# Four shared-expert tiles instead of three at the join of attention and experts, and a new order around it

### What does this kernel compute?

```python
def rope(x):                       # [B, S, N, H], pairs of H are rotated
    x1, x2 = x[..., 0::2], x[..., 1::2]
    return interleave(x1 * cos - x2 * sin, x2 * cos + x1 * sin)

def attention(x, wq, wk, wv, wo):  # x [8, 256, 256], 16 heads of 128
    q, k, v = x @ wq, x @ wk, x @ wv
    logits = (rope(q) / sqrt(128)) @ rope(k).T          # causal mask
    return softmax(logits) @ v @ wo

def moe(x, gate_w, w1, w3, w2, sw1, sw3, sw2):          # 2048 tokens of 256
    scores = softmax(x @ gate_w.T)                      # 8 experts
    topk_w, topk_idx = top_k(scores, 2); topk_w /= topk_w.sum()
    y_all = silu(x @ w1[e]) * (x @ w3[e]) @ w2[e]       # inner width 176
    y = sum(topk_w * y_all[topk_idx])
    shared = silu(x @ sw1) * (x @ sw3) @ sw2            # inner width 352
    return y + shared

x = x + attention(layernorm(x), ...)
x = x + moe(layernorm(x), ...)
```

### What does the change do?

A fourth shared tile (`S1` from 3 to 4) begins in the last heads. Its rows have a slot at the upper end of the `lo` weights, whose last group is used up by then. Its first up-product stands on TensorE before the output of the last head, its second after the two transposes `turn_s(0)` and `turn_s(1)`, which now precede the first expert tile's transpose. In the last heads the output of head 14 comes before the attention of head 15, the sum of the last head's rotation on VectorE comes after the probabilities of head 12, and the split of the first shared tile's rows comes ahead of head 11's. The residual and its statistics on VectorE come ahead of the first expert tile instead of within the loop. The loop at the end has 12 tiles instead of 13. The diff in full:

```diff
@@ -45,7 +45,7 @@
 REGION = B * S + P
 XROWS = E * REGION + E * P
 
-S1 = 3
+S1 = 4
 
 SEQS = 7
 NF = (TOP * SEQS * S - E * (P - 1) + P - 1) // P
@@ -173,7 +173,8 @@
         rows_at = results_at + (YSLOTS - 4) * D
         assert rows_at + DC * P <= NSTAGE * CH
         xs_slot = [t.rearrange("p (c s) -> p c s", c=DC)
-                   for t in (stage_all[:, rows_at:rows_at + DC * P], cosn[:, :], sinn[:, :], work[:, 0:DC * P])]
+                   for t in (stage_all[:, rows_at:rows_at + DC * P], cosn[:, :], sinn[:, :], whl[1][:, G * GE - DC * P:G * GE].bitcast(F32))]
+        assert max(ends) + SB * D <= G * GE - DC * P
         xs_t = [t[:, :].rearrange("p (a c s) -> p a c s", a=2, c=DC) for t in xnt_all]
 
         acts_s = work[:, 1024:1024 + 2 * SI].rearrange("p (a m) -> p a m", a=2)
@@ -226,7 +227,7 @@
         p_total = [bank[a][:, ST * E:ST * E + E] for a in (3, 4, 7)]
 
         def p_us(t, u):
-            return bank[((0, 1), (2, 3), (4, 5))[t][u] if t < S1 else 1 - u]
+            return bank[((0, 1), (2, 3), (4, 5), (0, 1))[t][u] if t < S1 else 1 - u]
         p_ue = [bank[0], bank[1]]
         p_as = [cut(2, P), cut(3, P)]
         p_yy = [bank[4], bank[5]]
@@ -598,6 +599,7 @@
                     sp.wait_ge(rope_mul, B * N)
                     rows_in(1)
                     rows_in(2)
+                    rows_in(3)
                 if g == 0:
                     part_in(0, 0, d0, ups_in)
                 else:
@@ -823,9 +825,10 @@
                 finished(13)
                 probs(15)
                 up_s(2, 0)
+                finished(14)
                 attended(15)
-                finished(14)
                 up_s(2, 1)
+                up_s(3, 0)
                 finished(15)
 
             def turn_rows(n, a):
@@ -866,6 +869,8 @@
                         pe.wait_ge(v_hi, B * 2 * G)
                     elif t == 2:
                         pe.wait_ge(max_done[1], B * N)
+                    elif t == 3:
+                        pe.wait_ge(sil_s_done, 1)
                     elif t == S1:
                         pe.wait_ge(acts_e_done, NJ - 1)
                     else:
@@ -876,6 +881,8 @@
                     pe.wait_ge(max_done[1], B * N - 1)
                 elif t == 2:
                     pe.wait_ge(pt_lo, B * N)
+                elif t == 3:
+                    pe.wait_ge(acts_s_done, 1)
                 elif t == S1:
                     pe.wait_ge(acts_e_done, NJ)
                 else:
@@ -889,6 +896,10 @@
                 pe.wait_ge(acts_s_done, t + 1)
                 if t == 0:
                     pe.wait_ge(sil_s_done, 2)
+                if t == 2:
+                    pe.wait_ge(as_lo, 1)
+                if t == 3:
+                    pe.wait_ge(as_lo, 2)
                 if t == S1:
                     pe.wait_ge(ae_lo, NJ)
                 for k in range(SB):
@@ -899,10 +910,10 @@
             def down_s(t):
                 pe.wait_ge(as_lo, t + 1)
                 if t == 0:
-                    pe.wait_ge(sil_s_done, S1)
+                    pe.wait_ge(sil_s_done, 3)
                     pe.wait_ge(downs_in, 64)
                 if t == 1:
-                    pe.wait_ge(acts_s_done, S1)
+                    pe.wait_ge(acts_s_done, 3)
                 if t == S1:
                     pe.wait_ge(ye_cp, NJ)
                 elif t > 1:
@@ -924,9 +935,9 @@
             def up_e(j, e):
                 pe.wait_ge(xe_lo, j + 1)
                 if j == 0:
-                    pe.wait_ge(sil_s_done, 1)
+                    pe.wait_ge(sil_s_done, S1)
                 if j == 1:
-                    pe.wait_ge(acts_s_done, 1)
+                    pe.wait_ge(acts_s_done, S1)
                 if j >= 2:
                     pe.wait_ge(acts_e_done, j - 1)
                 for c in range(DC):
@@ -992,17 +1003,18 @@
 
 
             closing()
+            turn_s(0)
+            turn_s(1)
             pe.wait_ge(first_plan_done, 2)
             e = {}
             for j in range(2):
                 e[j] = tile_expert(j)
+            up_s(3, 1)
             turn_x(0)
-            turn_s(0)
-            turn_s(1)
+            down_s(0)
+            turn_s(2)
             pe.wait_ge(experts_in, 16 * (2 * G - 1))
             up_e(0, e[0])
-            down_s(0)
-            turn_s(2)
             down_s(1)
             for j in range(NJ):
                 if j + 1 < NJ:
@@ -1010,7 +1022,9 @@
                 if j > 0:
                     up_e(j, e[j])
                 if j == 0:
-                    down_s(2)
+                    turn_s(3)
+                if j < 2:
+                    down_s(2 + j)
                 if j == TURN:
                     pe.wait_ge(resid_done, B)
                     turn_rows(B, 2)
@@ -1133,9 +1147,7 @@
                         rope_cosines((h + 4) % N)
                         rope_sines((h + 4) % N)
                     if h == 11 and b is LAST:
-                        dve.wait_ge(rope_mul, B * N)
-                        dve.wait_ge(rope_add, B * N - 1)
-                        rope_sum(nc.vector, N - 1)
+                        rows_low(0)
                     if h == 11 and b is not LAST:
                         xnt_low(b + 1)
                     if h % 4 == 1 and (b is not LAST or h < 12):
@@ -1170,8 +1182,6 @@
                             norm_mv(b + 1)
                         if h == 9:
                             norm_x(b + 1)
-                    elif h == 11:
-                        rows_low(0)
                     for n in split_now(b, h):
                         if lo_by(n) == 0:
                             split_lo(n)
@@ -1195,6 +1205,9 @@
                     att_lo(h)
 
                 probs_then_inverse(12)
+                dve.wait_ge(rope_mul, B * N)
+                dve.wait_ge(rope_add, B * N - 1)
+                rope_sum(nc.vector, N - 1)
                 biggest(14)
                 plan_tiles(0, 0)
                 attended(12)
@@ -1211,6 +1224,7 @@
                 plan_tiles(0, 5)
                 plan_tiles(0, 6)
                 attended(14)
+                rows_low(3)
                 probs_then_inverse(15)
                 nc.vector.memset(acts_e[:, :, I:], 0.0)
                 mult_s(0)
@@ -1443,26 +1457,29 @@
 
 
             closing()
-            low_x(0)
+            residual(LAST)
+            rows_stats(B, LAST)
+            rows_mv(B)
             low_s(0)
             mult_s(2)
             low_s(1)
+            mult_s(3)
+            low_x(0)
+            low_s(2)
+            add_s(0)
             mult_e(0)
-            add_s(0)
-            low_s(2)
+            add_s(1)
             for j in range(NJ):
                 if j + 1 < NJ:
                     low_x(j + 1)
+                if j == 0:
+                    low_s(3)
                 if j in (NJ - 4, NJ - 2):
                     rows_low(S1 + (j - NJ + 4) // 2)
-                if j == 0:
-                    residual(LAST)
-                    rows_stats(B, LAST)
-                    rows_mv(B)
-                else:
+                if j > 0:
                     mult_e(j)
                 if j < 2:
-                    add_s(j + 1)
+                    add_s(j + 2)
                 if j >= 1:
                     low_e(j - 1)
                 if j == TURN - 1:
@@ -1556,13 +1573,13 @@
                         exps(j0 + h + 2, (h + 2) % N)
                     if h == 11 and b is not LAST:
                         xnt_high(b + 1)
+                    if b is LAST and h == 11:
+                        rows_high(0)
                     if h % 2 == 1 and (b is not LAST or h < 12):
                         act.wait_ge(v_ps, b * 8 + 3 + h // 2)
                         values_hi((2 + h // 2) % 8)
                     act.wait_ge(o_ps, j0 + h + 1)
                     nc.scalar.copy(att[h % 2][0][:, :], p_o[:, h % 2, :]).then_inc(o_hi, 1)
-                    if b is LAST and h == 11:
-                        rows_high(0)
                     if b is not FIRST:
                         if h + soon == 4:
                             rows_turned(b, soon)
@@ -1592,9 +1609,9 @@
                     nc.scalar.copy(att[h % 2][0][:, :], p_o[:, h % 2, :]).then_inc(o_hi, 1)
 
                 probs_high(12)
+                scaled_by(13)
                 act.wait_ge(rope_add, j0 + 16)
                 qkt_high(15)
-                scaled_by(13)
                 exps(j0 + 14, 14)
                 attended(12)
                 rows_high(1)
@@ -1606,6 +1623,7 @@
                 probs_high(14)
                 scaled_by(15)
                 attended(14)
+                rows_high(3)
                 probs_high(15)
                 silu_s(0)
                 attended(15)
@@ -1630,8 +1648,8 @@
 
             def silu_s(t):
                 act.wait_ge(us_ps, 2 * t + 1)
-                if t == 2:
-                    act.wait_ge(as_ps, 1)
+                if t in (2, 3):
+                    act.wait_ge(as_ps, t - 1)
```

(7 more changed lines are left out.)

### What did one profiled run look like?

The page is one execution under the profiler, slowest core; times in us unless marked ns, Lnnn a source line. Parts: engine busy times, 40 slices in busy tenths (PEclk is TensorE's granted clock), DMA queues, the critical chain, the costliest instruction groups (busy, mean ns, idle before and its releaser), DMA issues.

```text
span 732.9 us, 16431 instructions
## 1 busy us (share of the span) xinstructions
PE 716.5 (98%) x5465; PEld 688.7 (94%) x5465; DVE 617.1 (84%) x1773; ACT 527.2 (72%) x1664; POOL 506.8 (69%) x531
## 2 busy tenths in 40 slices
PE   5999999999999999999999999999999989999998
PEld 5999999999999999999999989999999989999997
DVE  6888899989898989898989888989898857866567
ACT  5887777777777777677777776777777755666564
POOL 4997477787778777877787777777866614544554
PEclk9999999999999999999999999999999999999999
DMA  6654104321432133113312330121454363344292
GB/s 204 175 183 153 76 31 139 114 85 35 137 114 84 47 129 133 65 60 127 136 49 71 127 117 31 53 84 54 172 196 161 123 241 114 115 125 136 97 313 83
DMA packets 51211, 85.91 MB, mean 117 GB/s; under 512 B 8632, under 2 KB 43416, under 8 KB 49528
## 3 DMA queue, kind: packets, MB, share of 16 engines
q1 hardware_dynamic: 47080, 73.44, 30.2%
q0 software_dynamic: 4048, 11.42, 4.4%
HBM read 60.12 MB, written 44.59 MB: 143 GB/s over the span
## 4 chain that ended last, share of the span: by engine, by line
PE 70%; DVE 11%; POOL 10%; DMA 4%; issue 4%; ACT 1%; SPq 0%; POOLq 0%; DVEq 0%; ACTq 0%
PE bank L657 52%; POOL work L485 4%; PE bank L707 4%; DVE work L1084 4%; DMA rows_by_expert<-xn,slot 3%; POOL qkt_lo L1760 3%; PE bank L697 3%; PE bank L716 3%; DVE work L1077 2%; PE bank L921 1%; PE bank L940 1%; DVE work L1093 1%; PE bank L843 1%; POOL rows_by_expert L1892 1%; PE bank L699 1%
## 5 line engine op out<-in xcount | busy, mean ns | idle before, releaser
L485 POOL TENSOR_TENSOR work<-work 128x512 f32<-128x512 f32 x127 | 165.0, 1299 | 52.0 <-DVE work L1084 49.5
L1760 POOL TENSOR_TENSOR qkt_lo<-work,qkt_hi 128x512 fp32r<-128x512 f32 x112 | 145.0, 1294 | 71.9 <-ACT qkt_hi L1522 71.9
L1084 DVE TENSOR_TENSOR work<-bank,sinn 64x512 f32<-64x512 f32 x256 | 176.2, 688 | 3.4
L657 PE MATMUL bank<-xnt_hi,w_lo 128*128 128x256 f32 x512 | 149.0, 291 | 1.6 <-DVE xnt_lo L1115 0.9
L657 PE MATMUL bank<-xnt_hi,w_hi 128*128 128x256 f32 x512 | 145.6, 284 | 0.0
L657 PE MATMUL bank<-xnt_lo,w_hi 128*128 128x256 f32 x512 | 145.6, 284 | 0.0
L1522 ACT CAST qkt_hi<-work 128x512 fp32r<-128x512 f32 x112 | 69.6, 621 | 85.2 <-POOL work L485 84.9
L1529 ACT ACTIVATE work<-work,bias 128x128 f32<-128x128 f32 (+1 forms) x256 | 112.7, 441 | 0.4 <-DVE bias L1093 0.4
L1077 DVE TENSOR_TENSOR work<-bank,cosn 128x512 f32<-128x512 f32 x128 | 88.0, 687 | 21.0 <-PE bank L657 20.1
L657 PEld LDWEIGHTS bank<-xnt_hi,w_lo 128*128 128x128 f32 x512 | 98.6, 193 | 2.6 <-DVE xnt_lo L1409 1.1
L657 PEld LDWEIGHTS bank<-xnt_hi,w_hi 128*128 128x128 f32 x512 | 99.0, 193 | 0.4
(11 more groups left out here) (202 smaller groups left out, 2130.5 us busy)
## 6 DMA issues: line engine op xcount, KB each, us to landing
rows_by_expert<-in_zero_t SPq DMA_DIRECT2D x17, 1028.0 KB
weights_split<-stage SPq DMA_DIRECT2D x40, 176.0 KB, 2.1
w_lo<-weights_split SPq DMA_DIRECT2D x4, 1408.0 KB, 9.8
w_lo<-results_by_token SPq DMA_DIRECT2D x16, 256.0 KB, 4.9
w_lo<-rows_by_expert SPq DMA_DIRECT2D x24, 128.5 KB, 2.3
w_hi<-weights_split SPq DMA_DIRECT2D x2, 1536.0 KB, 6.8
stage<-in_L_ffn_w SPq DMA_DIRECT2D x32, 88.0 KB, 2.1
weights_split<-stage SPq DMA_DIRECT2D x20, 128.0 KB, 1.8
```

What stands on the lines that cost most here:

```text
L485: eng.tensor_tensor(roped[:, a], rope_cos[:, a], rope_sin[:, a], ALU.add).then_inc(rope_add, 1)
L657: mm = pe.matmul(out, lhs[a], rhs[b], start=start and n == 0, stop=stop and n == 2, skip_group_check=more)
L1084: op = nc.vector.tensor_tensor(rope_sin[lo:lo + 64, a], p_qk[a][hi:hi + 64, :, :], sn, ALU.mult)
L1760: nc.gpsimd.tensor_tensor(qkt[a][1][:, :, :], roped[:, a], qkt[a][0][:, :, :], ALU.subtract).then_inc(qkt_lo, 1)
```

### How long did it take before?

| what | value |
|---|---|
| time, median of 3 runs | 733.61 us (733.05 to 733.72) |
| profiled execution, its own time | 734.9 us |
| its span in the trace | 732.9 us |
| TensorE busy (PE) | 716.5 us, 98% |
| VectorE busy (DVE) | 617.1 us, 84% |
| ScalarE busy (ACT) | 527.2 us, 72% |
| GpSimd busy (POOL) | 506.8 us, 69% |
| chain that ended last, share of PE | 70% |
| DMA | 85.91 MB, mean 117 GB/s |

### Did it help?

New time over old: 0.9982, so close to no change.

| | before | changed |
|---|---|---|
| median of 20 runs each | 733.59 us (732.63 to 735.86) | 732.5 us (731.13 to 733.36) |
| ratio, 95% interval | | 0.9982 (0.9974 to 0.9989) |
| profiled execution, its own time | 734.9 us | 731.76 us |
| its span | 732.9 us | 729.7 us |
| PE busy | 716.5 us | 714.3 us |

The gain is 1.1 us, by the interval 0.8 to 1.9 us; 4.3 us were forecast.

What follows compares the result with a forecast made beforehand. TensorE, busy 98% of the span, was taken as the bound. Join waits 0.69 + 1.36 + 0.41 + 0.50 plus 1.6 us of clock make 4.6, less 0.3 for queues: 733.6 - 4.3 = 729.3 us, range 727.9 to 731.8.

Steps and rivals of the forecast that it cites:

- The loop has one turn less, and everything timed by turns in it keeps its place from its end: End loop: the fourth tile's 3.32 us of TensorE work moves to the join, so the gain is only the join's waste.
- About 1.6 us "are lost" to the clock after the stop: Join, after the 1.36 us stop: granted clock 0.60 over 4 us, so about 0.40 x 4 = 1.6 us lost.
- The stop for the first expert rows vanishes: Join: TensorE has work until about 598.9 us, past the rows' landing near 598.25 us, so the 1.36 us wait goes.
- Longer queues on ScalarE and VectorE give back 0.3 us: Before the first expert product: the extra split lengthens ScalarE's and VectorE's queue, which takes 0.3 us off the gain.
- the old 0.41 us: Join: TensorE's wait before the first expert product, 0.41 us, counted as gain.
- the 0.69 us gained just ahead of it: Join: TensorE's wait for the first tile's split rows, 0.69 us, counted as gain.
- the prediction's waits without the clock: Join: TensorE waits of 0.69, 1.36, 0.41 and 0.50 us counted as gain, less 0.3 us for longer queues.
- The forecast's other side: Join: late scatter and gather or a ScalarE stop over 1 us, clock falls, 1 to 2 us new waits: 735 us; slower 0.06.

### Why was the prediction wrong?

**What happened.** TensorE's stretch, from the transposes of head 12's probabilities to the last transposes of the end loop, became 2.7 us shorter when both kernels run it at full clock (142.8 to 140.2 us), and about 1.2 us of that was given back at the very end of the program, where GpSimd's drain of 7.3 us came to end behind the last store. The measured gain was 1.1 us (733.59 to 732.5 us; 0.8 to 1.9 us by the interval); 4.3 us and a range of 727.9 to 731.8 us had been forecast. Two terms make the difference: 1.6 us for a fall of the granted clock, which an ordinary run of the kernel before does not have (a second trace of it, of a run at 733.63 us, shows full clock), and 1.2 us for the drain, which had no term. 4.3 - 1.6 - 1.2 = 1.5 us.

**The stretch on TensorE.**

| kernel | stretch, us | wait for the first expert rows, us |
|---|---|---|
| before, first trace, clock 0.60 over 4 us | 144.30 | 1.36 |
| before, second trace, full clock | 142.78 | 1.39 |
| before with GpSimd's adds one turn later | 142.90 | 1.05 |
| new order, three tiles | 141.33 | 1.86 |
| changed, two traces | 140.23, 140.13 | none |
| changed without the last pair of adds | 140.36 | 0.39 |
| changed, fourth tile behind the gather | 139.76 | 0.40 |

**"The loop has one turn less, and everything timed by turns in it keeps its place from its end": false, one of the two steps that failed.** The end loop lost a turn, and nothing was counted for what that does at the end of the program. But GpSimd's adds of the experts' results start at a turn counted from the loop's beginning, and once started they run almost without a pause: 12 pairs from 702.80 us to 722.92 us in the changed kernel, 20.1 us. With a turn less, they end one turn nearer to the end. From the start of GpSimd's last add on, a drain of 7.3 to 7.4 us is recorded; it ended 2.2 us ahead of SyncE's readiness before (730.5 against 732.7 us), and 1.2 us behind it after (729.5 against 728.3 us). SyncE was ready 7.1 us after TensorE's last transposes of the loop in all eight traces, so the stores had kept pace with TensorE and the drain had not. Two experiments show that this sets the time. The changed kernel without its last pair of adds took 730.64 us, 1.6 us less than the changed kernel beside it. The kernel before with the adds merely one turn later took 734.51 us, 1.2 us more than before. GpSimd's adds end before TensorE's last matmul in all of these, so its busy row looks harmless; the drain shows only among the instructions at the program's end.

**About 1.6 us "are lost" to the clock after the stop: true of the trace that was read, not of the median that was forecast; the second step that failed, and the larger term.** The first trace had a granted clock of 0.60 over 4 us behind a stop of 1.36 us, a mean of its two levels, 1.2 and 2.4 GHz. The kernel before traced again had a stop of 1.39 us and full clock behind it, and a third trace of the same join a stop of 1.05 us and full clock. The difference in the stretch is 144.30 - 142.78 = 1.5 us, so the size was about right for a run in which the clock falls. How often it falls is an estimate, since one such trace was taken: at the profiled run's 734.9 us or above lay 4 of 20 runs of before, 2 of 29 in a second session and none of 21 in a third. A fall also does not follow from the stop alone, since a stop of the same length had none behind it; what else it takes is open. The profiled run's own time, 734.9 us against a median of 733.61 us, was a sign of it ahead of the result. The Trainium skill, page "TensorE: Matmul & The Clock Gate", section "What's actually happening", says of the start of a kernel that the number of matmuls at the slow clock varies between runs of the same kernel. The traces of this join, in the middle of a kernel, vary likewise: 0.60 in one and 1.00 in two.

**"The stop for the first expert rows vanishes": right.** No wait for them stood in the two traces of the changed kernel, and one of 0.39 us in a third, that of the kernel without its last pair of adds, whose gather took 3.2 us instead of about 2 us.

**Longer queues on ScalarE and VectorE give back 0.3 us: too small.** The changed kernel has new waits of 0.45 us (head 13's probabilities) and 0.51 us (first split activations) and keeps 0.22 us of the old 0.41 us. The first takes back most of the 0.69 us gained just ahead of it: the probabilities came no later than before, but TensorE, no longer held up for the first tile's rows, was there sooner. At full clock the terms read 0.69 + 1.39 + 0.41 + 0.52 = 3.0 us of old waits, less 1.2 us, so 1.8 us. The stretch became 2.7 us shorter. TensorE's idle time within it fell from 3.3 to 1.3 us, so 0.2 us are short pauses, and 0.5 us are in the recorded busy time of the same 1028 matmuls (139.5 to 139.0 us); the rest is rounding and the spread of the traces, and no row names a cause. That the prediction's waits without the clock, 3.0 - 0.3 = 2.7 us, equal the measured 2.7 us is luck: one term was 0.9 us too small, and 0.9 us came from where no term was.

**Which half did what.** The new order with three tiles had a stretch of 141.33 us, 1.5 us below before (142.8 us), and took 732.01 us beside 733.43 us, with the drain ending 2.2 us before SyncE was ready. With the fourth tile the stretch was another 1.1 us shorter, and the drain came to the surface, for about as much. So the order alone and the full change cannot be told apart in time (both 0.9986 of the kernel before, timed beside it), though for different reasons. The 1.1 us rests on one trace of the order alone, whose gather took 3.1 us; with a gather of 2.1 us, as in before, it would be an estimated 0.2 us.

**The warning in the prediction.** The forecast's other side was a stop over 1 us with a fall of the clock in the new kernel. Neither was seen in the two traces of the changed kernel around the join; the loss came from where no term had been set.

### What carries over to other kernels?

When work is moved out of a loop, ask of everything that starts at a fixed turn how far it then ends from the end, and follow each engine to its last instruction, the drain and the semaphores at the program's end included, not to its last busy record. A term that rests on one event of one trace, such as a fall of the granted clock, counts with the share of runs that show it; a profiled execution that is slower than the median by about the size of that term is the warning. Here one turn of about 3.4 us was taken out of the loop and the second engine had 2.2 us to spare, so the last 1.2 us were lost; they come back only once that engine's work has been moved as well.

### What did the runs show of the hardware?

- GpSimd's drain at the end of the program took 7.31 to 7.48 us in all eight traces, recorded from the start of its last add, while SyncE's took 7 ns, VectorE's 0.46 us, ScalarE's 0.56 us and TensorE's 1.3 us. The Trainium skill, page "VectorE: DVE Perf Modes", section "The DRAIN you can't avoid", speaks of drains of about 12 ns on all five engines ahead of and behind a kernel, which it puts down to the runtime. Those here are recorded under a line of the kernel, so they need not be the same ones; only SyncE's 7 ns is as short. What GpSimd waits for in its drain was not tried.
- The clock may or may not be low behind a stop of the same length at the same place: 0.60 after 1.36 us, 1.00 after 1.39 us, and 1.00 after 1.86 us in the kernel with the new order and three tiles.
- In the six traces in which TensorE waited for them, the first expert rows land 16.4 to 17.9 us after the start of head 12's transposes: the gather starts after 14.2 to 14.9 us and takes 2.0 to 3.2 us. With the late landing, the kernel with four tiles waited 0.39 us and the one with three 1.86 us: the fourth tile is also a reserve against a late gather.
